# DLRM tower with a two-layer CIN: leftover rows of layer 1 stacked in float32r, and another order of the head

**Profiler page.** One profiled execution on the slowest core, in us unless ns is written; L12 is line 12 of the kernel. 1 busy time (PEld: TensorE's weight loads), 2 busy tenths in 40 slices (PEclk: granted clock), 3 DMA queues, 4 the chain that ended last, 5 costly groups with the idle time before them and its releaser, 6 DMA issues.

```text
span 938.8 us, 18198 instructions
## 1 busy us (share of the span) xinstructions
PE 910.9 (97%) x3626; PEld 668.2 (71%) x3626; DVE 742.8 (79%) x2388; ACT 640.3 (68%) x2191; POOL 714.1 (76%) x408
## 2 busy tenths in 40 slices
PE   4599999999999999999999999999999999999998
PEld 2377777777777777777777777777777777777774
DVE  7677888887788888778888877888887778888882
ACT  2267777776777767777776777776776777777663
POOL 6767888777888888888988888887776676767661
PEclk9799999999999999999999999999999999999999
DMA  8121222211122221111222111122111111111000
GB/s 312 30 56 42 57 56 56 55 37 38 39 53 56 55 55 42 39 39 50 56 55 56 44 40 38 46 56 55 53 48 36 36 39 53 53 53 53 1 1 0
DMA packets 34022, 47.86 MB, mean 51 GB/s; under 512 B 11201, under 2 KB 13809, under 8 KB 33874
## 3 DMA queue, kind: packets, MB, share of 16 engines
q1 hardware_dynamic: 30322, 45.76, 17.3%
q0 software_dynamic: 3680, 1.89, 1.4%
HBM read 9.00 MB, written 0.00 MB: 10 GB/s over the span
## 4 chain that ended last, share of the span: by engine, by line
PE 94%; DVE 4%; DMA 1%; issue 1%; SPq 0%; ACT 0%; DVEq 0%
PE bank L827 25%; PE bank L829 25%; PE bank L828 25%; PE acc L814 15%; PE x_bank L777 1%; DVE acc_v L657 1%; PE bank L891 1%; DMA k_of_sb<-in_k_of 1%; PE bank L744 1%; DVE rolled L565 1%; PE acc L799 1%; DVE rows L575 1%; DVE w_lo L587 0%; DVE sums L722 0%; PE bank L870 0%
## 5 line engine op out<-in xcount | busy, mean ns | idle before, releaser
L381 POOL TENSOR_TENSOR acc_p<-acc_p,terms 128x1024 f32<-128x1024 f32 x223 | 535.7, 2402 | 169.1 <-ACT terms L498 166.2
L657 DVE SCALAR_TENSOR_TENSOR acc_v<-bank,scale,acc_v 128x128 f32<-128x128 f32 x1984 | 535.6, 342 | 162.2 <-PE bank L829 161.7
L498 ACT ACTIVATE terms<-bank,scale 128x128 f32<-128x128 f32 x1792 | 487.9, 383 | 224.3 <-PE bank L829 224.3
L827 PE MATMUL bank<-w_hi,cur_hi 128*128 128x512 f32 x1024 | 469.6, 459 | 3.6 <-DVE acc_v L657 2.2
L829 PE MATMUL bank<-w_hi,cur_lo 128*128 128x512 f32 x1024 | 405.8, 396 | 0.0
L828 PE MATMUL bank<-w_lo,cur_hi 128*128 128x512 f32 x1024 | 405.1, 396 | 0.0
L827 PEld LDWEIGHTS bank<-w_hi,cur_hi 128*128 128x128 f32 x1024 | 192.9, 188 | 87.5 <-issue 30.0
L828 PEld LDWEIGHTS bank<-w_lo,cur_hi 128*128 128x128 f32 x1024 | 193.1, 189 | 76.0 <-issue 37.1
L829 PEld LDWEIGHTS bank<-w_hi,cur_lo 128*128 128x128 f32 x1024 | 192.9, 188 | 46.1
L814 PE MATMUL acc<-z,w 128*128 128x512 f32 x320 | 163.0, 592 | 0.6 <-DVE z L611 0.6
L611 DVE TENSOR_TENSOR z<-rolled,x_bank 128x512 f32<-128x512 f32 (+1 forms) x155 | 105.0, 678 | 1.9 <-issue 0.5
(11 more groups left out here) (77 smaller groups left out, 219.7 us busy)
## 6 DMA issues: line engine op xcount, KB each, us to landing
rolled<-x_rep SPq DMA_DIRECT2D x496, 64.0 KB, 2.0
rolled<-x_rep SPq DMA_DIRECT2D x31, 192.0 KB
w<-in_w SPq DMA_DIRECT2D x1, 2048.0 KB
w_top_sb<-in_w_top SPq DMA_DIRECT2D x2, 512.0 KB, 13.3
next_rows<-in_tbl,next_ids POOLq DMA_INDIRECT x64
small_ids<-in_small_ids SPq DMA_DIRECT2D x1, 832.0 KB, 4.8
rows<-in_tbl,ids_sb POOLq DMA_INDIRECT x51
small_rows<-in_small_rows SPq DMA_DIRECT2D x1, 704.0 KB, 9.4
```

The source lines that it names most:

```text
L381: nc.gpsimd.tensor_tensor(acc4_p[:, par], acc4_p[:, par], terms[:, place], ALU.add).then_inc(s_added_p, 1)
L498: last = nc.scalar.activation(dest[:, c, hh], bank[:, N2 * hh:N2 * (hh + 1)], ACT.Copy, scale=scale[:, par, h, d:d + 1])
L657: nc.vector.scalar_tensor_tensor(out=total, in0=src, scalar=x_h, in1=total, op0=ALU.mult, op1=ALU.add).then_inc(s_added_v, 1)
L827: nc.tensor.matmul(bank[:], hi, w2_hi[:, g], start=True, stop=False)
```

**Starting point.**

| what | before |
|---|---|
| time, median of 3 (lowest to highest) | 940.51 us (938.83 to 941.34) |
| the profiled execution's own time | 940.66 us |
| its span | 938.8 us |
| TensorE busy, matmuls | 910.9 us (97%), 3626 instructions |
| VectorE busy | 742.8 us (79%) |
| ScalarE busy | 640.3 us (68%) |
| GpSimd busy | 714.1 us (76%) |
| chain that ended last | 94% TensorE, 4% VectorE, 1% DMA |
| TensorE from 80 to 640 us | busy without a gap, granted clock 1.00 |

**Task.**

```python
# e: (512, 32, 32), 32 embedding rows (fields) of 32 values per example
def _cin_forward(inputs, filters):          # filters: (1, 1024, 128) and (1, 4096, 128)
    x0 = inputs
    prev = inputs
    outs = []
    for W in filters:
        z = jnp.einsum('bhd,bmd->bhmd', x0, prev)
        b, h, m, d = z.shape
        z = z.reshape(b, h * m, d)
        cur = jnp.einsum('bpd,pn->bnd', z, W[0])
        cur = jax.nn.relu(cur)
        prev = cur
        outs.append(cur)
    result = jnp.concatenate(outs, axis=1)
    return jnp.sum(result, axis=-1)
z = _cin_forward(e, (filter_0, filter_1))
h = jnp.concatenate([z, dense_ctx], axis=1)
h = jnp.maximum(h @ W_top1 + b_top1, 0.0)
h = jnp.maximum(h @ W_top2 + b_top2, 0.0)
y = h @ W_top3
```

**Modification.** The fifth product's rows are taken as 96 rows, high part, rest and high part again of the 16 leftover rows (each padded to 32), against weights stacked as high, high and rest, so one float32r matmul takes the place of the float32 one. It needs a ScalarE copy (`few_hi`) and a VectorE subtraction (`few_lo`) per tile, and the DMA and the product of that group come first in the tile's layer 1, its matmul last. In the head there are six warm matmuls in place of three, which wait for W2's arrival and no longer for its rests; VectorE makes the shifted copies ahead of the last rest of W2; the rests of the dense layer move into tile 1; 13 fields of the second block in place of 16 are gathered before the tiles.

```diff
-EARLY = 16
+FEW = 3 * F
+EARLY = 13
-WARM = 3
+WARM = 6
-PRODUCT = [16, 18, 20, 22, 24]
+PRODUCT = [16, 18, 20, 22, 14]
+FEW_HI = 15
+FEW_LO = 18
...
# SyncE, shift(tile)
+                sp.dma_start(rolled[0:FEW, J - 1], x_rep[F // 2:F // 2 + FEW]).then_inc(
+                    s_rolled[J - 1], 16)
                 for j in range(J - 1):
...
-                sp.dma_start(rolled[0:3 * F, J - 1], x_rep[F // 2:F // 2 + 3 * F]).then_inc(
-                    s_rolled[J - 1], 16)
...
# ScalarE
+            act.wait_ge(s_w1, 1)
+            nc.scalar.activation(w_few[:], w1[0:FEW, J - 1], ACT.Copy).then_inc(s_w_few_hi, 1)
...
+            def few_hi(tile):
+
+                act.wait_ge(s_z_few, tile + 1)
+                if due(tile):
+                    act.wait_ge(s_l1, J * tile)
+                nc.scalar.activation(few[:], z1[0:FEW, J - 1], ACT.Copy).then_inc(s_few_hi, 1)
...
# VectorE
-            for n, g in enumerate(range(0, G, 2)):
...
+            dve.wait_ge(s_w_few_hi, 1)
+            nc.vector.tensor_tensor(w_few[2 * F:], w1[2 * F:FEW, J - 1],
+                                    w_few[2 * F:].bitcast(F32), ALU.subtract).then_inc(
+                                        s_w_few, 1)
+            for n in range(G // 2 - 1):
+                rest_of_w2(n)
...
+            def few_lo(tile):
+
+                dve.wait_ge(s_few_hi, tile + 1)
+                part = few[F:2 * F]
+                nc.vector.tensor_tensor(part, z1[F:2 * F, J - 1], part.bitcast(F32),
+                                        ALU.subtract).then_inc(s_few, 1)
...
+                        if isinstance(tile, int) and tile == 1 and s == 1:
+                            rests_of_dense()
...
             move_first()
+            rest_of_w2(G // 2 - 1)
...
# TensorE
-            pe.wait_ge(s_ident, 16)
-            pe.wait_ge(s_w1, 1)
-            pe.wait_ge(s_w2_lo, G // 2)
...
             def first_layer1():
 
+                pe.wait_ge(s_ident, 16)
+                pe.wait_ge(s_w2_in, 16)
                 for _ in range(WARM):
                     nc.tensor.matmul(acc1[:], ident[:], w2[:, 0], start=True, stop=True)
                 transposes(-2, 0)
                 first_rolled(J - 1)
                 for j in range(J - 1):
                     first_rolled(j)
+                pe.wait_ge(s_w1, 1)
                 layer1(0, 0)
                 transposes(-1, 1)
+                pe.wait_ge(s_w_few, 1)
                 for j in range(1, J):
                     layer1(0, j)
...
             def layer1(tile, j):
 
+                if j == J - 1:
+                    pe.wait_ge(s_few, tile + 1)
+                    nc.tensor.matmul(acc1[:], w_few[:], few[:], start=False, stop=True).then_inc(
+                        s_l1, 1)
+                    return
...
                 nc.tensor.matmul(acc1[:], w1[:, j], z1[:, j], start=j == 0,
-                                 stop=j == J - 1).then_inc(s_l1, 1)
+                                 stop=False).then_inc(s_l1, 1)
...
# mix
+                if not due(tile):
+                    pe.wait_ge(s_w2_lo, g // 2 + 1)
...
# layer1_rows
-            if j == J - 1 and p >= F // 2:
+            if j == J - 1 and (q == 3 or i >= F // 2):
                 continue
```

More of the change, by code:

```diff
@@ L156, in tower @@
         z1 = sb("z1", [P, J, COLS])
+        few = sb("few", [FEW, COLS], F32R)
+        w_few = sb("w_few", [FEW, N1], F32R)
         cur1_hi = sb("cur1_hi", [P, 2, COLS], F32R)
@@ L200, in tower @@
         s_w1 = sem("s_w1")
+        s_w_few_hi = sem("s_w_few_hi")
+        s_w_few = sem("s_w_few")
         s_zeroed = sem("s_zeroed")
@@ L218, in tower @@
         s_z1 = sem("s_z1")
+        s_z_few = sem("s_z_few")
+        s_few_hi = sem("s_few_hi")
+        s_few = sem("s_few")
         s_l1 = sem("s_l1")
@@ L324, in shift @@
                 sp.wait_ge(s_x_rep, tile + 1)
+                if again:
+                    sp.wait_ge(s_z_few, tile)
+                sp.dma_start(rolled[0:FEW, J - 1], x_rep[F // 2:F // 2 + FEW]).then_inc(
+                    s_rolled[J - 1], 16)
                 for j in range(J - 1):
                     if again:
-                        sp.wait_ge(s_z1, J * (tile - 1) + j + 1)
+                        sp.wait_ge(s_z1, (J - 1) * (tile - 1) + j + 1)
                     for q in range(Q):
@@ L331, in shift @@
                             s_rolled[j], 16)
-                if again:
-                    sp.wait_ge(s_z1, J * tile)
-                sp.dma_start(rolled[0:3 * F, J - 1], x_rep[F // 2:F // 2 + 3 * F]).then_inc(
-                    s_rolled[J - 1], 16)
             shift(1)
@@ L469, in copy_x @@
                 if due(tile - 1):
-                    act.wait_ge(s_z1, J * tile)
+                    act.wait_ge(s_z_few, tile)
+                    act.wait_ge(s_z1, (J - 1) * tile)
                 dest, x_t = (x_rep, x_bank) if due(tile) else (x_first, first_x_bank)
                 nc.scalar.activation(dest[:], x_t[:], ACT.Copy).then_inc(s_x_rep, 1)
+            def few_hi(tile):
[3 more added lines that the diff above has]
+                nc.scalar.activation(few[:], z1[0:FEW, J - 1], ACT.Copy).then_inc(s_few_hi, 1)
             def relu_hi(tile, par):
@@ L510, in pair_of_tiles @@
                             copy_x(tile, par)
+                        for tile, _, _ in layer1_work(pair, p, s, FEW_HI):
+                            few_hi(tile)
                         for tile, _, par in layer1_work(pair, p, s, CUR1_HI):
@@ L538, in _ @@
                 nc.vector.memset(part[:], 0.0).then_inc(s_zeroed, 1)
-            nc.vector.memset(z1[3 * F:, J - 1], 0.0).then_inc(s_zeroed, 1)
             dve.wait_ge(s_small_ids, 48)
@@ L584, in _, with rest_of_w2 @@
             nc.vector.tensor_tensor(w1[:], w1[:], w1_back[:], ALU.add).then_inc(s_w1, 1)
-            for n, g in enumerate(range(0, G, 2)):
+            def rest_of_w2(n):
+                g = 2 * n
                 dve.wait_ge(s_w2_hi, n + 1)
@@ L589, in _, with rests_of_dense @@
                                             s_w2_lo, 1)
[L590 to L598, removed]
+            def rests_of_dense():
+                dve.wait_ge(s_dense_hi, 2)
+                nc.vector.tensor_tensor(dense_f[F:2 * F], dense[F:2 * F],
+                                        dense_f[F:2 * F].bitcast(F32), ALU.subtract).then_inc(
+                                            s_dense_f, 1)
+                nc.vector.tensor_tensor(w_dense_f[2 * F:], w_dense[2 * F:],
+                                        w_dense_f[2 * F:].bitcast(F32), ALU.subtract).then_inc(
+                                            s_dense_f, 1)
+            dve.wait_ge(s_w_few_hi, 1)
[4 more added lines that the diff above has]
+                rest_of_w2(n)
+            dve.wait_ge(s_zeroed, 3)
             def product1(tile, j):
-                rows = slice(0, P if j < J - 1 else 3 * F)
+                few_rows = j == J - 1
+                rows = slice(0, FEW if few_rows else P)
                 if due(tile):
                     shifted, x = rolled[rows, j], x_bank[rows]
-                    dve.wait_ge(s_rolled[j], 16 * (Q if j < J - 1 else 1) * tile)
-                    dve.wait_ge(s_l1, J * (tile - 1) + j + 1)
+                    dve.wait_ge(s_rolled[j], 16 * (1 if few_rows else Q) * tile)
+                    if few_rows:
+                        dve.wait_ge(s_few, tile)
+                    else:
+                        dve.wait_ge(s_l1, J * (tile - 1) + j + 1)
                 else:
@@ L610, in product1 @@
                     dve.wait_ge(s_first[j], 1)
-                nc.vector.tensor_tensor(z1[rows, j], shifted, x, ALU.mult).then_inc(s_z1, 1)
+                nc.vector.tensor_tensor(z1[rows, j], shifted, x, ALU.mult).then_inc(
+                    s_z_few if few_rows else s_z1, 1)
+            def few_lo(tile):
[3 more added lines that the diff above has]
+                                        ALU.subtract).then_inc(s_few, 1)
             def move_first():
@@ L710, in pair_of_tiles @@
                                 product1(u, j)
+                        for u, _, _ in layer1_work(pair, p, s, FEW_LO):
+                            few_lo(u)
                         for u, _, par in layer1_work(pair, p, s, CUR1_LO):
@@ L774, in transposes @@
                     pe.wait_ge(s_x_rep, tile + 2)
-                    pe.wait_ge(s_z1, J * (tile + 2))
+                    pe.wait_ge(s_z_few, tile + 2)
+                    pe.wait_ge(s_z1, (J - 1) * (tile + 2))
                 for d in range(TD):
@@ L809, in layer1 @@
             def layer1(tile, j):
-                pe.wait_ge(s_z1, J * tile + j + 1)
+                if j == J - 1:
[3 more added lines that the diff above has]
+                    return
+                pe.wait_ge(s_z1, (J - 1) * tile + j + 1)
                 if j == 0 and due(tile):
```

**Outcome.** Run time went down by 1.2%.

| what | before | after |
|---|---|---|
| time, median of four (lowest to highest) | 940.55 us (938.83 to 941.34) | 929.49 us (927.83 to 930.26) |
| ratio, 95% interval | | 0.9883 (0.9867 to 0.9900) |
| the profiled execution's own time, its span | 940.66 us, 938.8 us | 929.39 us, 927.6 us |

The kernel is 1.2% faster, 11.1 us, where 22.3 us were forecast (940.5 to 918.2).

A forecast was written before the change was run, and what follows sets the result against it. TensorE was taken to bound the kernel, busy 97% of the span: 940.5 - 19.5 (steady saving) - 4.8 (head) + 1.5 (stall) + 0.5 (shifting DMAs) = 918.2 us. Predicted 918 us, 8 in 10 between 914 and 925.

The forecast's parts named there:

- a VectorE subtraction priced at a fixed 0.65 us: Steady part, per tile: VectorE gets one more subtraction of 512 columns, some 0.65 us, nearly all the slack of six banks.
- the denser VectorE stretch: Steady part: VectorE hands banks back about 0.9 us late, so TensorE stalls 0.05 us per tile, 1.5 us.
- the saving on TensorE: Fifth layer-1 matmul as one float32r pass: 0.23 us for 0.86, 0.63 us less on 31 tiles, 19.5 us.
- the head: Before the tiles: earlier warming and shifted copies move the first mixing matmul from 46.2 to about 41.4 us, 4.8 us.
- the late shifting DMAs: After the head: the next tile's shifting DMAs follow less early and give back some 0.5 us.
- The rival: Every tile: denser VectorE work and the wait for stacked rows stall TensorE over 0.8 us, ending near 942 us; slower 0.02.
- 2.0 us of stall and late DMAs: Two losses in the sum: 1.5 us of TensorE stall in the tiles and 0.5 us from less early shifting DMAs.

The follow-up runs named there:

- step 8: The kernel after the change, with the stacked-rows VectorE subtraction at step 8 of the following tile instead of step 2: 922.74 us, ratio 0.9811.

**Why the prediction was wrong, and where it was right.**

- **Wrong: a VectorE subtraction priced at a fixed 0.65 us.** This is the main cause of the missing time: the forecast counted the subtraction as VectorE work that the slack of the PSUM banks nearly covers. Per tile the change adds a 32x512 subtraction with both operands in SBUF, at a step where GpSimd adds up halves of its own accumulator, also in SBUF. In eight tiles the subtraction began about half a us ahead of that addition and took 2.3 to 2.4 us in place of 0.68; VectorE's accumulations came late, the PSUM banks with them, and TensorE stood still for 0.7 us. These eight tiles came out 0.4 us longer than before the change. In nine others the addition was already under way, the subtraction took 0.9 to 1.3 us, and the tiles were no longer for it. With one operand read from PSUM, at the same size and place, all subtractions took 0.68 us and the kernel 922.9 us, 6.6 us less than the 929.5 of the changed kernel; with the subtraction at a step where GpSimd is mostly idle it took 922.7 us. Of the 11.3 us between forecast (918.2) and result this is more than half: 6.6 us by the medians, 5.9 us by the eight tiles.
- **The Trainium skill agrees on the kind of conflict.** "SBUF — State Buffer", section "Who interferes with whom", says that a VectorE instruction with two SBUF inputs contends with a GpSimd instruction that reads SBUF, and one with at most one SBUF input, outside the two-port modes, does not. The trace agrees: 2.39 us against 0.68 us under the same addition. The same section says that issue order decides who blocks. The records do not show it so: the subtraction starts at 480.43 us, GpSimd's addition at 480.97 us, and the subtraction is the one that ends late, at 482.82 us.
- **Undersized: the denser VectorE stretch, 0.05 us per tile.** The forecast took the moved product at step 14 to be nearly covered by the slack of six banks. In the changed kernel a tile gains 0.41 and 0.63 us in turn, also with the subtraction left out; in the tiles that gain 0.41 a weight load waits 0.39 us for VectorE's accumulations. With the product put at step 6, beside an idle time, each tile gains 0.62 to 0.64 us and the kernel takes 919.0 us, 3.8 us less than with only the subtraction moved (4.9 less when each is held against the kernel before on its own chip). The term was 1.5 us; the tiles alone show 3 us, and most of the rest of the gain lies in the tail below.
- **Not counted: the dense layer's two subtractions, which the change moves from the head into tile 1.** The sum had nothing for them. Over tile 1 TensorE needed 28.69 us; with them moved eight steps on it needed 26.63, so they cost 2.1 us. They too have both operands in SBUF and took 1.41 and 1.67 us beside GpSimd, 0.68 each when alone. Moving them won nothing for the kernel (930.4 us, one execution), since what they pushed back met GpSimd in turn.
- **Not counted: the tail.** From the last tile's transposes to the end it takes 85.0 us (927.6 - 842.6) where it took 85.1 (938.8 - 853.7), though two of the stacked matmuls, worth 1.26 us, lie in it. VectorE runs there without a pause from the sum over the finished blocks on, and TensorE waits for one of the last tile's products, 0.64 us before and 1.33 us after:

```profile
870.63 1.12 PE L814 MATMUL acc<-z,w 128*128 128x512 f32 x2 [0.64 <-DVE z L611]
859.79 1.12 PE L870 MATMUL acc<-z,w 128*128 128x512 f32 x2 [1.33 <-DVE z L647]
```

With the subtraction left out the wait is 0.63 us and the tail 84.1 us; with product and subtraction both at the later steps it is 0.63 us and 83.8 us, the full gain of 1.3 us. Which part of the change makes the wait was not isolated: the subtraction starts only behind the product that TensorE waits for, and the sums over the finished blocks ahead of it, with both operands in SBUF, change their own durations too.
- **Right: the saving on TensorE.** One float32r pass in place of two float32 passes takes 0.23 us in place of 0.86 in the chain, and with the product at step 6 all but two of the tiles are shorter by just that.
- **Right: the head.** The warm matmuls behind the one-hot matmuls, and the shifted copies ahead of the last weight rest, bring the first mixing matmul from 46.2 to 41.8 us, 4.4 us where 4.8 was forecast. The further 0.5 us for the late shifting DMAs did not show up as a TensorE wait: up to the next transposes (63.73 and 59.29 us) the lead stayed 4.4 us.
- **The rival, a slower kernel through stalls of over 0.8 us in every tile,** named the right path, VectorE handing banks back late, but a stall of about that size hit eight tiles and not 31. That VectorE's lateness would depend on what GpSimd does was in neither the sum nor the rival.

A sign was in the kernel before. On its timeline GpSimd adds from 442.00 to 446.87 us, and VectorE's sum from SBUF beside it takes three times the 0.41 us that it takes elsewhere, as at 500.41 us:

```profile
442.00 4.87 POOL L381 TENSOR_TENSOR acc_p<-acc_p,terms 128x1024 f32<-128x1024 f32 x2
...
445.93 1.22 DVE L288 SCALAR_TENSOR_TENSOR sum_p<-acc_p,sum_p 128x256 f32 x1
...
500.41 0.41 DVE L288 SCALAR_TENSOR_TENSOR sum_p<-acc_p,sum_p 128x256 f32 x1
```

The mean on the profile's page hides it; minimum and maximum of a line, or the same instruction in several tiles, show it.

Added up by the intervals: 5.9 us for the long subtractions, some 3 for the product at step 14, 2.1 for the dense layer's pair, 1.2 in the tail, 0.4 in the head and 0.6 in one tile near 440 us make 13.2 us; 2.0 us of stall and late DMAs had been allowed for, which leaves 11.2 of the 11.3.

What stays open: why the tile that starts near 440 us takes 27.4 to 27.5 us in every version without the long subtraction, also without any (VectorE's two sums of 0.41 us take about 1 us there, beside long GpSimd additions; no run isolated it); and the two subtractions, near 431 and 645 us, that are long with step 8 too, beside GpSimd additions without a pause, and were not tried.

**What to carry to other kernels.**

Before a VectorE instruction with both operands in SBUF is added to a kernel in which GpSimd works in SBUF, look at what GpSimd does at that step: here the price was not its own duration but the time until GpSimd's addition was over, and 0.55 us more. Read one operand from PSUM where it can be, or place the instruction where GpSimd is idle and where VectorE idles before its next release of banks, and check that what it pushes back does not land in the same conflict. A saving on the bounding engine is worth its full size only as long as the engine that frees its buffers keeps its schedule, so compare the time per tile, tile by tile, and not the mean.

**What the runs showed of the hardware that was not expected.**

- A 32x512 VectorE subtraction from SBUF and SBUF took 0.68 us alone and 2.39 us when its normal end lay just 0.14 us inside a GpSimd addition (480.43 + 0.68 = 481.11 against 480.97); it ended 0.56 us after that addition did. The 16 subtractions of the kernel after that met this addition all ended 0.54 to 0.56 us after it, whichever of the two had started first. From PSUM and SBUF it took 0.68 us, 31 times out of 31.
- The overlap with the issue of a gather on GpSimd (0.96 us) did not lengthen it (0.68 us at 399.07 us).
- What GpSimd pays is smaller: its 128x256 addition behind that one took 1.00 us in place of 0.73, and a 128x1024 one 2.81 in place of 2.40.
